# Edge network of a two-layer graph kernel: the gather indices are made by GpSimd, one whole record a tile, in place of VectorE

**Trace summary.** The page is one execution under the profiler, slowest core; times in us unless marked ns, Lnnn a source line. Parts: engine busy times, 40 slices in busy tenths (PEclk is TensorE's granted clock), DMA queues, the critical chain, the costliest instruction groups (busy, mean ns, idle before and its releaser), DMA issues. The chain is left out here.

```text
span 5618.6 us, 84973 instructions
## 1 busy us (share of the span) xinstructions
PE 2930.3 (52%) x21843; PEld 2574.7 (46%) x21844; DVE 2378.6 (42%) x6149; ACT 776.4 (14%) x1646; POOL 4091.2 (73%) x4962
## 2 busy tenths in 40 slices
PE   6444444442333333330566665666655577777776
PEld 5333333331333333330555555556553466666663
DVE  7555555552323333328433333333333444444444
ACT  0111111110000000000111111111112222222222
POOL 1588888886888888880688888888882277777771
PEclk9766656665555555555787778777775699999998
DMA  2200000002222222220343434444434233333332
GB/s 83 107 10 11 11 11 11 11 11 71 72 70 72 71 70 72 70 67 3 27 35 35 35 35 35 35 35 35 35 36 124 75 77 77 78 78 78 75 78 63
DMA packets 299981, 293.29 MB, mean 52 GB/s; under 512 B 61764, under 2 KB 239105, under 8 KB 298912
## 3 DMA queue, kind: packets, MB, share of 16 engines
q0 software_dynamic: 200128, 176.61, 20.1%
q1 hardware_dynamic: 96926, 103.02, 6.4%
q10 hardware_dynamic: 2880, 13.11, 0.6%
HBM read 198.61 MB, written 93.92 MB: 52 GB/s over the span
## 5 line engine op out<-in xcount | busy, mean ns | idle before, releaser
L1087 POOL DMA_INDIRECT sums_dram<-we_merged_rows,we_idx x832 | 1286.1, 1546 | 420.2 <-issue 204.3
L1731 POOL DMA_INDIRECT ed_bg<-b_rows_dram,ed_idx x832 | 807.0, 970 | 262.6 <-issue 248.1
L796 POOL DMA_INDIRECT sc_k<-k_rows_dram,sc_idx x832 | 826.1, 993 | 145.7 <-POOL sc_idx L785 130.8
L642 POOL DMA_INDIRECT records_dram<-rec_out,row_idx x784 | 780.1, 995 | 208.2 <-POOL rec_out L629 164.7
L880 PE MATMUL ps_q<-tab,sc_oht 128*128 x1664 | 386.9, 427 | 737.5 <-DVE sc_oht L809 737.5
L880 PEld LDWEIGHTS ps_q<-tab,sc_oht 128*128 128x128 f32 x1664 | 359.2, 328 | 769.0 <-issue 769.0
L1238 PE MATMUL ps_merged<-we_rows,we_same_dst 128*128 128x129 f32 x1664 | 335.3, 364 | 588.7 <-issue 441.1
L1238 PEld LDWEIGHTS ps_merged<-we_rows,we_same_dst 128*128 128x128 f32 x1664 | 286.5, 259 | 624.1 <-issue 613.1
L1140 DVE SCALAR_TENSOR_TENSOR we_firsts<-we_merged_rows,lane_unmark,two_marks 128x4 f32<-128x4 f32 x208 | 46.3, 222 | 1014.2 <-ACT we_merged_rows L1183 1014.2
L824 DVE TENSOR_TENSOR sc_prods<-ps_q,sc_k 128x1024 f32<-128x1024 f32 x104 | 127.4, 1225 | 802.6 <-DMA sc_k<-k_rows_dram,sc_idx 802.6
L1765 DVE TENSOR_TENSOR vals<-vals,ps_ed_s 128x128 f32 x832 | 239.0, 287 | 381.6 <-PE ps_ed_s L1862 291.7
(11 more groups left out here) (291 smaller groups left out, 6541.3 us busy)
## 6 DMA issues: line engine op xcount, KB each, us to landing
sc_lane_rows<-lanes_dram SPq DMA_DIRECT2D x104, 256.0 KB, 3.3
ed_lane_rows<-lanes_dram SPq DMA_DIRECT2D x104, 256.0 KB
sc_k<-k_rows_dram,sc_idx POOLq DMA_INDIRECT x832, 2.5
sums_dram<-we_merged_rows,we_idx POOLq DMA_INDIRECT x832, 3.3
ed_bg<-b_rows_dram,ed_idx POOLq DMA_INDIRECT x832
sums_dram<-zero_rows ACTq DMA_DIRECT2D x20, 640.0 KB, 9.8
records_dram<-rec_out,row_idx POOLq DMA_INDIRECT x784
mi_rows<-sums_dram SPq DMA_DIRECT2D x48, 256.0 KB, 4.3
```

The lines of the kernel that those rows point to most:

```text
L642: pool.indirect_dma_start(c.rec_rows, bass.IndirectOffsetOnAxis(ap=idx[:, b, j:j + 1], axis=0), out[:, b, j, :], None, bounds_check=SLOTS ...
L796: pool.indirect_dma_start(kg[:, r, k * F:(k + 1) * F], None, c.k_dram[:, :], bass.IndirectOffsetOnAxis(ap=idx[:, r, k, C_DST:C_DST + 1], a ...
L1087: pool.indirect_dma_start(c.acc_dram[k][:, :], bass.IndirectOffsetOnAxis(ap=idx[:, r, k:k + 1], axis=0), rows[:, r, k, 0:F], None, compute ...
L1731: pool.indirect_dma_start(bg[:, r, k * F:(k + 1) * F], None, c.b_dram[:, :], bass.IndirectOffsetOnAxis(ap=idx[:, r, k:k + 1], axis=0)).the ...
```

**Old kernel.**

| | us |
|---|---|
| median of 3 runs (lowest, highest) | 5620.18 (5615.22, 5623.94) |
| profiled execution: time, span | 5620.35, 5618.6 |
| busy over the span: PE, PEld, DVE, ACT, POOL | 2930.3, 2574.7, 2378.6, 776.4, 4091.2 |
| gathers of the edge network: first start, last start | 4453.2, 5512.5 |
| gathers of the score stage: first start, last start | 1383.6, 2534.9 |

**Task.**

```python
# N = 6250 nodes, 128 features, 100000 edges (sorted by dst)
# layer 0: scores = sum(q[src] * k[dst]) / sqrt(D) + edge_attr_8; softmax over the edges of a src;
#          out = segment_sum(v[src] * weights, dst) @ Wo.T + bo;  x = layernorm(x + out)
def _L1_gnn_ref(x, edge_features, edge_idx, eW1, eb1, eW2, eb2, nW1, nb1, nW2, nb2):
    row, col = (edge_idx[0], edge_idx[1])
    edge_in = jnp.concatenate([x[row], x[col], edge_features], axis=-1)
    h = jax.nn.silu(edge_in @ eW1 + eb1)
    edge_feat = jax.nn.silu(h @ eW2 + eb2)
    agg = jax.ops.segment_sum(edge_feat, row, num_segments=x.shape[0])
    node_in = jnp.concatenate([x, agg], axis=-1)
    return jax.nn.silu(node_in @ nW1 + nb1) @ nW2 + nb2
# x = layernorm(x + out of layer 1)
```

**Patch.** GpSimd makes the indices itself. Ahead of each gather it copies one record of 128 x 16 floats, that of the next tile, into `ed_idx` as integers, waits for its own copy of the tile before, and gathers with the destination column of it; VectorE's cast of four columns a group is gone. `ed_idx` grows from 4 to 64 integers per group and partition, and `ed_efs` moves into columns of `work` that the stage doesn't otherwise use.

```diff
@@ -1698,11 +1698,11 @@
         ohf = sb("ed_ohf", [P, RING, G, P], F32)
         oht = sb("ed_oht", [P, RING, G, P], BF16)
         att = sb("ed_attr_t", [P, 2, P], BF16)
-        idx = sb("ed_idx", [P, RING, G], I32)
+        idx = sb("ed_idx", [P, RING, G, R], I32)
         bg = sb("ed_bg", [P, RING, G * F], F32)
         attr = sb("ed_attrs", [P, RING, P], BF16)
         ht = sb("ed_hts", [P, 2, GP], F32)
-        ef = sb("ed_efs", [P, 2, G, F], F32)
+        ef = c.work[:, NT * 3:NT * 3 + 2 * GP].rearrange("p (b k f) -> p b k f", b=2, k=G)
         pst = t.enter_context(nc.psum_tensor("ps_ed_oht", [P, 1024], BF16))
         psz = [t.enter_context(nc.psum_tensor(f"ps_z{b}", [P, 512], F32)) for b in range(2)]
         pso = [t.enter_context(nc.psum_tensor(f"ps_ed_o{b}", [P, 512], F32)) for b in range(2)]
@@ -1723,22 +1723,28 @@
             def _(pool):
                 pool.memset(attr[:, :, :], 0.0).then_inc(s_pad, 1)
 
+                def index(g, r, k):
+                    if k == 0:
+                        wait_count(pool, s_b[r], (g - r) * (16 * G // RING))
+                    pool.tensor_copy(idx[:, r, k, :], c.rec[:, bass.ds(g * G + k, 1), :].rearrange("p t r -> p (t r)")
+                                     ).then_inc(s_idx, 1)
+
                 def gather(g, r):
-                    pool.wait_ge(s_idx, g + 1)
                     wait_count(pool, s_z, g - RING + 1)
-                    pool.sem_inc(s_turn, 1)
                     for k in range(G):
+                        ahead, slot, there = (g, r, True) if k + 1 < G else group_at(g, r, 1, NG)
+                        if there:
+                            index(ahead, slot, (k + 1) % G)
+                        pool.wait_ge(s_idx, G * g + k + 1)
+                        pool.sem_inc(s_turn, 1)
                         pool.indirect_dma_start(bg[:, r, k * F:(k + 1) * F], None, c.b_dram[:, :],
-                                                bass.IndirectOffsetOnAxis(ap=idx[:, r, k:k + 1], axis=0)
+                                                bass.IndirectOffsetOnAxis(ap=idx[:, r, k, C_DST:C_DST + 1], axis=0)
                                                 ).then_inc(s_b[r], 16)
+                index(0, 0, 0)
                 each_group(pool, gather)
 
             @block.vector
             def _(dve):
-                def index(g, r):
-                    wait_count(dve, s_b[r], (g - r) * (16 * G // RING))
-                    dve.tensor_copy(idx[:, r, :], c.rec[:, bass.ds(g * G, G), C_DST]).then_inc(s_idx, 1)
-
                 def front(g, r):
                     dve.wait_ge(s_lr[r // 2], ring_count(g, r, 16))
                     wait_count(dve, s_z, g - RING + 1)
@@ -1765,7 +1771,7 @@
                         dve.tensor_tensor(acc, acc, pss[r % 2][:, k * P:(k + 1) * P], ALU.add).then_inc(s_add, 1)
 
                 def step(g, r):
-                    for by, work in ((3, index), (2, front), (0, by_edges), (-3, back)):
+                    for by, work in ((2, front), (0, by_edges), (-3, back)):
                         at, slot, there = group_at(g, r, by)
                         if there:
                             work(at, slot)
@@ -1788,7 +1794,7 @@
                     dve.wait_ge(s_bias, n)
                     dve.scalar_tensor_tensor(out=b2k[:, :], in0=b2p[:, j, :], scalar=c.ident[:, j:j + 1],
                                              in1=b2k[:, :], op0=ALU.mult, op1=ALU.add).then_inc(s_bias, 1)
-                each_group(dve, step, lead=3, lag=3, rings=2)
+                each_group(dve, step, lead=2, lag=3, rings=2)
 
             @block.scalar
             def _(act):
```

**Outcome.** Change in run time: +1.7%.

The kernel after takes 5714.62 us in the median of 8 runs (5707.61 to 5719.51), the kernel before 5619.01 us on the same chip; the ratio is 1.0168, 95% interval 1.0157 to 1.0179. That is 95.6 us more. The forecast was 5690 us, 71 us more, with a range up to 5715 us. The profiled execution took 5709.72 us, its span is 5708.0 us, 89.4 us longer than before.

A forecast was written before the change was run, and what follows sets the result against it. GpSimd's gathers were taken to bound the edge network: copies at 0.095 us a gather add 79 us, the head start takes off 8 us, so +71 us gives 5690 us, range 5660 to 5715 us.

The forecast's parts named there:

- The bound: Edge network: GpSimd sets the pace with 832 gathers at 1.275 us each; the cast VectorE loses buys nothing.
- The copy's price: Edge network, GpSimd's chain: copy takes 0.21 us, hides 0.14 us of the gap; +0.08 us a gather, +62 to +66 us.
- two prices: Copy in the edge network, priced from the score stage: 0.08 us a gather undisturbed, 0.11 us over the whole stage; 0.095 taken.
- whole-stage price: Score stage's whole length a gather, 1.385 us, 0.11 us more than the edge network: the copies cost +92 us.
- head start: Start of the edge network: first gather no longer waits for VectorE's cast, up to 9 us earlier, 8 us taken.
- The other side: Edge network: copy lies wholly in the 0.30 us gap, gathers keep 1.25 us, 5611 us; faster 0.03, within 0.2% 0.03.

**Why the prediction was right, and where it was 25 us short.**

**The bound.** The forecast said that GpSimd's row of gathers sets the length of the edge network, so that the cast taken from VectorE buys nothing and whatever is put on GpSimd is paid. That is shown: with only the cast put back on VectorE, and the rest of the change kept, the kernel took 5626.89 us beside 5623.71 us of the kernel before (ratio 1.0002, 0.9992 to 1.0011). The main cause of the 95.6 us is the copy between the gathers. Moving the edge values, the wider index tile and the other synchronisation have no share that can be measured.

**The copy's price.** It was read from the score stage, which already ran copy and gather in turn: 0.21 us of copy, 0.14 us of it hidden in a wait of 0.30 us that was there anyway. The kernel after shows the same pattern, 0.21 + 0.16 + 0.97 = 1.34 us a step at the median against 1.25 us. The 0.092 us between the two medians (1.341 and 1.249) make 76 us of the 97 us that the gathers take longer from first to last start.

**The term that was mis-sized.** The forecast had two prices, 0.08 us a gather from the undisturbed steps of the score stage and 0.11 us from its whole length, and took 0.095 us, 79 us. Measured is 1.391 - 1.275 = 0.117 us, 97 us. The shading down from the whole-stage price had no row behind it; 0.11 us, less the head start, would have given 5704 us. The forecast laid the gap between its two prices to more long gathers; in the score stage of the kernel before, eight pauses alone make 13 us of it. That 5714.62 us still lies inside the range to 5715 us is luck: the forecast was 25 us short, and three of the eight runs lay above 5715 us. The 97 us are in these parts, which add up to 98 us, one more, as the usual step is a median:

- The usual step is 0.092 us longer, 76 us. The forecast had 0.08 us, 66 us. In it the gather takes 0.967 us at the median when a copy runs ahead of it, 0.944 us in the kernel before; the score stage of the kernel before, from which the price was read, has 0.957 us. It is not the index tile: with that kept and the cast on VectorE it is 0.945 us. The other half of the gap is not special to the edge network: in the kernel after, the gather of the unchanged score stage takes 0.966 us as well, and that stage's gathers take 4.8 us longer from first to last start (1156.1 against 1151.3 us).
- Seven times, every 104 gathers, a step takes 3.15 us in place of 1.34 us, together 12.7 us. The score stage of the kernel before has eight such steps, of 2.99 us, one in 96 gathers, and they are in its whole-stage price.
- Contention with VectorE. While it builds the one-hot `ed_ohf`, GpSimd's gather or copy is held. What the long ones take above the usual one was 19 us in gathers before and is 12 us in gathers and 14 us in copies after, 7 us more. With that one-hot left out the change costs 90.0 us in place of 95.6 us, a difference that is within the scatter of the runs.
- One copy near the start took 2.89 us, 2.7 us too long, held until VectorE's memset of `vals` was over.

The score stage's gathers before and after:

```profile
L796 POOL DMA_INDIRECT sc_k<-k_rows_dram,sc_idx x832: 949/957/1473, 1383.6 to 2534.9; - x167
L796 POOL DMA_INDIRECT sc_k<-k_rows_dram,sc_idx x832: 940/966/1510, 1384.2 to 2540.3; - x167
```

The trace of the kernel after shows the pause and the memset, and the trace of the kernel before shows the contention as it was there already:

```profile
4444.63 5.29 DVE L1779 MEMSET vals<- 128x6272 f32 x1 [1.66 <-issue]
...
4445.79 0.21 POOL L1729 CAST ed_idx<-records 128x16 int32<-128x16 f32 x1
4446.16 0.99 POOL L1740 DMA_INDIRECT ed_bg<-b_rows_dram,ed_idx  x1 [0.17 <-POOL ed_idx L1729]
4447.15 2.89 POOL L1729 CAST ed_idx<-records 128x16 int32<-128x16 f32 x1
...
4600.61 0.97 POOL L1740 DMA_INDIRECT ed_bg<-b_rows_dram,ed_idx  x1 [0.16 <-POOL ed_idx L1729]
4601.57 0.21 POOL L1729 CAST ed_idx<-records 128x16 int32 x1
4603.76 0.96 POOL L1740 DMA_INDIRECT ed_bg<-b_rows_dram,ed_idx  x1 [1.98 <-issue]
```

```profile
5049.76 0.68 DVE L1755 TENSOR_TENSOR ed_ohf<-iota,lanes 128x512 f32<-128x512 f32 x1
5049.94 1.32 POOL L1731 DMA_INDIRECT ed_bg<-b_rows_dram,ed_idx  x1 [0.30 <-issue]
```

The memset ended at 4449.92 us and the copy of 4447.15 us at 4450.04 us. A copy and two gathers that began earlier in the same memset were not held (0.21, 1.03 and 0.99 us), and no run leaves the memset out, so that it held this copy is read from the two ends. The copy is the stage's fourth, and in the three other kernels with a copy a gather the fourth copy (2.62 to 2.90 us) also ends 0.11 to 0.13 us after that memset. The gather of 5049.94 us began inside the one-hot's 0.68 us, with 0.50 us of it left, and took 0.38 us more than its neighbours. That is the pattern of the kernel before: of 71 gathers that began in a one-hot with over 0.2 us of it left, 70 were longer by what was left less 0.13 us, within 0.01 us, and none of the 66 that began with at most 0.12 us left was over 0.02 us longer.

The Trainium skill, "SBUF — State Buffer", section "Who interferes with whom", says that a VectorE instruction with two inputs from SBUF contends with a GpSimd instruction that reads SBUF. In its section "Summary: rules for kernel authors" the same page of the Trainium skill says that the one of the two that comes second is fully blocked. For GpSimd coming second behind `ed_ohf`, whose two inputs both lie in SBUF, the traces agree: all 58 gathers over 1.05 us before, and all 40 such gathers and 51 long copies after, overlap it, and without it no gather of the kernel before is over 1.022 us. The other way round they don't: 161 one-hots of the kernel before began while a gather was running, and the longest took 0.70 us, where 0.68 us is usual.

**The head start.** Eight microseconds were forecast because the first gather no longer waits for VectorE's first cast. It came 8.5 us earlier, at 4444.76 us in place of 4453.22 us. 97.0 less 8.5 us is 88.5 us, and the spans of the two profiled executions differ by 89.4 us. The medians of the runs differ by 95.6 us, 7 us more than the edge network accounts for. The score stage's 4.8 us could be most of that; as each kernel has one trace, and the edge network of the kernels profiled begins up to 14 us apart, this isn't shown.

**The other side.** The forecast named one rival: the copy might have vanished wholly in the 0.30 us wait, being shorter than it. It doesn't, because 0.16 us of the wait come back behind the copy. Nor would a smaller copy have helped much: with one number a partition in place of sixteen the copy takes 195 in place of 204 ns and the kernel 5710.48 us, beside 5714.62 us. The Trainium skill, "GPSIMD Engine Reference", section 3.1, names a cost of dispatch that each GpSimd instruction has, a broadcast to its cores and a call in a wrapper. A copy whose length hardly depends on its size agrees with such a fixed part.

**What stays open.** No run here shows what the steps of 3.15 us are. They stand behind gathers 112, 216, 320 and so on (the first gather is 0) in all of the kernels with a copy a gather, also with two copies a gather, so the place doesn't follow the number of copies or the time; with one copy a group there are steps of 2.4 us at the same gathers, and with the cast on VectorE there are none. Nor does a run show why a gather behind a copy is 0.02 us longer, or why the gather of the unchanged score stage takes 0.966 us in the four kernels with a copy a gather in the edge network and 0.957 or 0.958 us in the four others.

**What to carry to other kernels.**

Where one engine's row of issues sets the length of a stage, price whatever is moved onto it as a whole step, from a stage that already runs that form, and take that stage's whole length over its count: the undisturbed steps leave out pauses and contention, here about a fifth of the cost, 21 of 97 us. An idle gap in front of an instruction hides only what remains once the new instruction has brought its own gap, here 0.14 of 0.30 us. A copy of 128x1 on GpSimd took nearly as long here as one of 128x16, so the number of copies counts: one for four gathers brought the loss from 96 to about 29 us, and the copy on an engine with time to spare brought it to nothing.

**What the runs showed of the hardware that was not expected.**

- A copy on GpSimd takes 195 ns for 128x1 and 204 ns for 128x16. Two in a row start 0.14 us apart, though each is shown as 0.20 us.
- An indirect gather is lengthened by a VectorE comparison of two operands in SBUF inside which it begins, in 70 of 71 cases of the kernel before by what was left of that instruction less 0.13 us; with that instruction gone the median of the kernel before fell from 5618.75 to 5598.37 us, though VectorE was not the bound.
- A copy on GpSimd was held through the end of a VectorE memset of 128x6272 floats: 2.89 us in place of 0.20 us. A copy and two gathers that began earlier in the same memset were not.
- In the stages where GpSimd copies between indirect transfers, and only there, a longer step recurs: by 1.2 or 1.8 us every 104 gathers in the edge network, by 1.7 us every 96 gathers in the score stage, and by 2.1 us every 112 of the 784 indirect writes into `records_dram`. The 832 indirect writes into `sums_dram`, with no copy between them, have none. The same pause in the score stage of the kernel before:

```profile
1538.66 0.20 POOL L785 CAST sc_idx<-records 128x16 int32 x1
1540.69 1.01 POOL L796 DMA_INDIRECT sc_k<-k_rows_dram,sc_idx  x1 [1.82 <-issue]
```
